# Implied semaphore waits left out of TensorE's stream, and GpSimd's query rotation tied to the state update

### What is the reference?

```python
def _cosformer(x, Wq, bq, Wk, bk, Wv, bv, Wo, bo):
    Q = (x @ Wq + bq).reshape(Bsz, Tlen, H, dh)
    ...
    Qp, Kp = jax.nn.relu(Q), jax.nn.relu(K)
    Qc, Qs = (Qp * cosw, Qp * sinw)
    Kc, Ks = (Kp * cosw, Kp * sinw)
    ...
    def step(carry, inp):
        S_cos = S_cos + kc[..., :, None] * v[..., None, :]
        S_sin = S_sin + ks_[..., :, None] * v[..., None, :]
        z_cos = z_cos + kc
        z_sin = z_sin + ks_
        num = jnp.einsum('bhi,bhij->bhj', qc, S_cos) + jnp.einsum('bhi,bhij->bhj', qs, S_sin)
        den = jnp.sum(qc * z_cos + qs * z_sin, axis=-1)
        den = jnp.maximum(den, 1e-06)[..., None]
        return ((S_cos, S_sin, z_cos, z_sin), num / den)
    ...
    return out @ Wo + bo
# layer 0's experts, on the slots of each expert:
h = jax.nn.silu(jnp.einsum('ecd,edh->ech', disp, W1)) * jnp.einsum('ecd,edh->ech', disp, W2)
out = jnp.einsum('ech,ehd->ecd', h, W3)
```

### Which lines change?

TensorE's program loses waits that an earlier wait of its own, or the producer's order, already implies: in the experts' blocks, ahead of queries, keys, turned outputs, state part, update, projection, turned tiles and logits. The four waits for bank 1 become the last reader alone, handed on in a list. GpSimd's rotation gets a wait more: the queries of step i are rotated when `update_tensor(i - 1)` is done (`c_U`), which stands behind `inter_tensor(i - 2)` in TensorE's program. No instruction that computes is added, removed or moved.

```diff
@@ experts_tensor
-                pe.wait_ge(S["e_ws"], NB * e + m + 1)
-                pe.wait_ge(S["e_xT"], e + 2 if e else half + 1)
+                if half == 0:
+                    pe.wait_ge(S["e_ws"], NB * e + m + 1)
+                if n == 0 or (e == 0 and n == 1):
+                    pe.wait_ge(S["e_xT"], e + 2 if e else half + 1)
@@ keys_tensor
-            pe.wait_ge(S["c_hl"], n // G4 + 2)
+            if i % 8 == 0:
+                pe.wait_ge(S["c_hl"], n // G4 + 2)
             pe.wait_ge(S["c_Va"], i)
@@
-    def keys_turned1(self, i, xadd, h1, h3, lg):
+    def bank1_read(self, before):
+        for name, value in before:
+            self.pe.wait_ge(self.S[name], value)
+
+    def keys_turned1(self, i, before):
         pe, S = self.pe, self.S
         pe.wait_ge(S["c_Kr"], i + 1)
-        pe.wait_ge(S["c_KTc"], i)
-        self.bank1_read(xadd, h1, h3, lg)
+        self.bank1_read(before)
...
-    def bank1_read(self, xadd, h1, h3, lg):
-        pe, S = self.pe, self.S
-        pe.wait_ge(S["c_x"], xadd)
-        pe.wait_ge(S["c_h1"], h1 + 1)
-        pe.wait_ge(S["c_h3"], h3)
-        pe.wait_ge(S["c_lg"], lg)
-
-    def queries_block(self, m, j, scores):
+    def queries_block(self, m, j):
...
-        pe.wait_ge(S["c_hl"], m + 2)
-        pe.wait_ge(S["c_Qp"], 8 * (m + 1) + j)
-        pe.wait_ge(S["c_Sm"], scores)
+        if j == 0:
+            pe.wait_ge(S["c_hl"], m + 2)
@@ outputs_turned
         pe.wait_ge(S["c_On"], i + 1)
-        pe.wait_ge(S["c_Sm"], i + 1)
@@ inter_tensor
-        pe.wait_ge(S["c_On"], i)
         pe.wait_ge(S["c_Qr"], i + 1)
@@ update_tensor
-        pe.wait_ge(S["c_Kr"], i + 1)
         pe.wait_ge(S["c_Vr"], i + 1)
-        pe.wait_ge(S["c_state"], 2 * i)
         pe.wait_ge(S["c_Sm"], max(0, i))
@@
-    def output1_tensor(self, n, h1, h3, lg):
+    def output1_tensor(self, n, before):
         pe, S, b = self.pe, self.S, n // TB
         pe.wait_ge(S["c_OTc"], 2 * n + 2)
-        pe.wait_ge(S["c_KTc"], min(2 * NT, 2 * n + 4))
-        pe.wait_ge(S["c_Wog"], b + 1)
-        self.bank1_read(n, h1, h3, lg)
+        if n % TB == 0:
+            pe.wait_ge(S["c_Wog"], b + 1)
+        self.bank1_read(before)
@@ tiles_turned (logits_tensor likewise)
         pe.wait_ge(S[sem], m + 1 + (sem == "c_xn1"))
-        pe.wait_ge(S["c_KTc"], KT)
-        self.bank1_read(xadd, h1, h3, lg)
+        self.bank1_read(before)
@@ l1_tensor: the last reader of bank 1 is handed on
+        bank1 = [("c_h1", 2)]
...
-                self.keys_turned1(i + 1, xadd, h1, h3, lg)
+                self.keys_turned1(i + 1, bank1)
+                bank1 = [("c_KTc", i + 2)]
...
-                self.output1_tensor((i - 2) // 2, h1, h3, lg)
-                xadd += 1
-                lg += with_logits
+                n, logits = (i - 2) // 2, []
+                if i % 8 == 0 and i >= 16:
+                    self.logits_tensor(i // 8 - 2, bank1)
+                    bank1, logits = [], [("c_lg", i // 8 - 1)]
+                self.output1_tensor(n, bank1)
+                bank1 = [("c_x", n + 1)] + logits
@@ first_queries
-        pe.wait_ge(S["c_hl"], h + 1)
+        if j == 0:
+            pe.wait_ge(S["c_hl"], h + 1)
@@ queries_gpsimd
         g.wait_ge(S["c_Qp"], 8 * (i // 8 + 1) + 4 * (h + 1))
         g.wait_ge(S["c_inter"], max(0, i - 1))
+        g.wait_ge(S["c_U"], i)
```

More of the change, by code:

```diff
@@ L1544, in output1_tensor, with tiles_turned @@
         ins.then_inc(S["c_Y"], 1)
-    def tiles_turned(self, xn, sem, m, KT, xadd, h1, h3, lg):
+    def tiles_turned(self, xn, sem, m, before):
         pe, S = self.pe, self.S
         pe.wait_ge(S[sem], m + 1 + (sem == "c_xn1"))
-        pe.wait_ge(S["c_KTc"], KT)
-        self.bank1_read(xadd, h1, h3, lg)
+        self.bank1_read(before)
         for t in range(G4):
@@ L1554, in tiles_turned, with logits_tensor @@
         ins.then_inc(S["c_xT" + sem[-1]], 1)
-    def logits_tensor(self, m, xadd, KT):
+    def logits_tensor(self, m, before):
         pe, S = self.pe, self.S
         pe.wait_ge(S["c_h3"], m + 1)
-        pe.wait_ge(S["c_x"], xadd)
-        pe.wait_ge(S["c_KTc"], KT)
+        self.bank1_read(before)
         for t in range(G4):
@@ L1572, in l1_tensor @@
         known = lambda i: 0 <= i < steps
-        xadd = h1 = h3 = lg = 0
         pe.wait_ge(S["c_setup"], 4)
@@ L1579, in l1_tensor @@
         self.first_turned(1)
-        h1 += 1
         for j in range(4, 8):
@@ L1588, in l1_tensor @@
             if 0 <= i and i // 8 + 1 < NGRP:
-                self.queries_block(i // 8 + 1, i % 8, i)
+                self.queries_block(i // 8 + 1, i % 8)
             if known(i - 1):
@@ L1600, in l1_tensor @@
                 m = i // 8 + 2
-                self.tiles_turned(self.xn1, "c_xn1", m, min(steps, i + 2), xadd, h1, h3, lg)
-                h1 += 1
+                self.tiles_turned(self.xn1, "c_xn1", m, bank1)
+                bank1 = [("c_h1", m + 2)]
             if known(i) and i % 8 == 7 and i >= 8:
                 m = i // 8 - 1
-                self.tiles_turned(self.xn1, "c_xn3", m, min(steps, i + 2), xadd, h1, h3, lg)
-                h3 += 1
+                self.tiles_turned(self.xn1, "c_xn3", m, bank1)
+                bank1 = [("c_h3", m + 1)]
             if i >= 2 and i % 2 == 0:
-                with_logits = i % 8 == 0 and i >= 16
-                if with_logits:
-                    self.logits_tensor(i // 8 - 2, (i - 2) // 2, min(steps, i + 2))
-                self.output1_tensor((i - 2) // 2, h1, h3, lg)
-                xadd += 1
-                lg += with_logits
+                n, logits = (i - 2) // 2, []
[4 more added lines that the diff above has]
+                bank1 = [("c_x", n + 1)] + logits
             if known(i + 1):
@@ L2143, in moe_tensor @@
         self.gate_up_tensor(0, 1)
-        self.logits_tensor(NGRP - 2, NT - 1, steps)
-        self.output1_tensor(NT - 1, NGRP, NGRP - 1, NGRP - 2)
+        self.logits_tensor(NGRP - 2, [("c_h3", NGRP - 1)])
+        self.output1_tensor(NT - 1, [])
         pe.wait_ge(S["c_OTc"], steps)
@@ L2153, in moe_tensor @@
         self.gate_up_tensor(0, 4)
-        self.tiles_turned(self.xn1, "c_xn3", NGRP - 1, steps, NT, NGRP, NGRP - 1, NGRP - 1)
+        self.tiles_turned(self.xn1, "c_xn3", NGRP - 1, [("c_x", NT), ("c_lg", NGRP - 1)])
         self.comb_tensor(1)
@@ L2162, in moe_tensor @@
                     if gi == 1:
-                        self.logits_tensor(NGRP - 1, NT, steps)
+                        self.logits_tensor(NGRP - 1, [("c_h3", NGRP)])
                         pe.wait_ge(S["m_ct"], 2)
```

### Where does the old version spend its time?

One profiled execution on the slowest core, in us unless ns is written; L12 is line 12 of the kernel. 1 busy time (PEld: TensorE's weight loads), 2 busy tenths in 40 slices (PEclk: granted clock), 3 DMA queues, 4 the chain that ended last, 5 costly groups with the idle time before them and its releaser, 6 DMA issues.

```text
span 951.4 us, 33132 instructions
## 1 busy us (share of the span) xinstructions
PE 850.4 (89%) x13750; PEld 716.7 (75%) x13750; DVE 651.1 (68%) x1731; ACT 439.6 (46%) x953; POOL 386.1 (41%) x397
## 2 busy tenths in 40 slices
PE   6799975699985889889999999999999988799998
PEld 5577754699974677778878788888788877677676
DVE  7778773656625645655787977887868778466754
ACT  5465532543336535436465564563654543242321
POOL 6247777044452542544546345555423433100000
PEclk9999985799997999999999999999999999999999
DMA  9632100543211000000100001000000000000000
GB/s 294 206 116 91 37 22 7 168 120 118 83 48 56 24 3 3 25 3 3 47 4 26 3 3 48 3 3 6 4 3 4 3 3 3 2 12 12 23 23 23
DMA packets 47939, 40.13 MB, mean 42 GB/s; under 512 B 3601, under 2 KB 42784, under 8 KB 47408
## 3 DMA queue, kind: packets, MB, share of 16 engines
q1 hardware_dynamic: 44320, 32.84, 11.3%
q0 software_dynamic: 3328, 5.16, 1.7%
q10 hardware_dynamic: 144, 0.02, 0.0%
HBM read 23.90 MB, written 15.84 MB: 42 GB/s over the span
## 4 chain that ended last, share of the span: by engine, by line
PE 72%; DVE 15%; issue 7%; ACT 2%; DMA 2%; POOL 1%; SPq 0%; ACTq 0%; DVEq 0%; POOLq 0%
PE psum L1417 9%; PE psum L1542 7%; PE psum L1515 6%; PE psum L1491 5%; PE psum L1127 5%; PE psum L2095 4%; PE psum L1471 4%; PE psum L2128 4%; PE psum L1445 3%; PE psum L1457 3%; PE psum L1152 3%; PE psum L1427 3%; PE psum L1530 3%; PE psum L421 1%; DVE sb_a_o L1933 1%
## 5 line engine op out<-in xcount | busy, mean ns | idle before, releaser
L2020 POOL TENSOR_TENSOR sb_a_qr<-sb_h,sb_a_csq 128x512 f32<-128x512 f32 x64 | 80.2, 1274 | 132.6 <-PE psum L1491 132.6
L2020 POOL TENSOR_TENSOR sb_a_qr<-sb_a_qp,sb_a_csq 128x512 f32<-128x512 f32 (+1 forms) x64 | 71.6, 1140 | 130.0 <-PE psum L1491 130.0
L1417 PE MATMUL psum<-sb_wkv,sb_a_hs 128*128 128x512 f32 x384 | 121.9, 425 | 2.7 <-DVE sb_a_kb L1882 1.2
L1654 ACT ACTIVATE sb_a_vr<-sb_a_va,sb_consts 128x520 f32<-128x520 f32 x128 | 86.4, 726 | 4.3 <-DVE sb_a_va L1889 3.6
L1515 PE MATMUL psum<-sb_a_vr,sb_a_kb 64*64 64x130 f32 x1920 | 74.3, 280 | 3.9 <-issue 3.9
L1491 PE MATMUL psum<-sb_a_mid,sb_a_qr 64*64 64x65 f32 x2048 | 71.6, 218 | 7.0 <-issue 7.0
L1542 PE MATMUL psum<-sb_a_wo,sb_a_ot 128*128 128x128 f32 x512 | 68.5, 287 | 7.6 <-issue 7.2
L282 POOL DMA_INDIRECT disp<-sb_h,sb_slot x64 | 64.6, 1009 | 21.8 <-issue 16.8
L1417 PEld LDWEIGHTS psum<-sb_wkv,sb_a_hs 128*128 128x128 f32 x384 | 62.4, 189 | 13.7 <-issue 2.2
L1631 ACT ACTIVATE sb_h<-psum,sb_cols 128x512 f32<-128x512 f32 x32 | 22.0, 688 | 107.2 <-PE psum L1445 107.2
L1542 PEld LDWEIGHTS psum<-sb_a_wo,sb_a_ot 128*128 128x128 f32 x512 | 62.1, 197 | 12.0 <-issue 10.5
(11 more groups left out here) (285 smaller groups left out, 2014.2 us busy)
## 6 DMA issues: line engine op xcount, KB each, us to landing
sb_e_w<-in_w SPq DMA_DIRECT2D x24, 256.0 KB, 3.0
chosen<-sb_empty SPq DMA_DIRECT2D x8, 512.0 KB, 6.2
sb_a_g<-chosen SPq DMA_DIRECT2D x12, 256.0 KB, 3.2
disp<-sb_empty SPq DMA_DIRECT2D x4, 650.0 KB, 9.8
sb_e_x<-disp SPq DMA_DIRECT2D x7, 325.0 KB, 4.9
sb_a_wo<-in_wo SPq DMA_DIRECT2D x4, 512.0 KB, 5.0
out<-sb_x SPq DMA_DIRECT2D x7, 256.0 KB, 2.3
sb_x<-in_x SPq DMA_DIRECT2D x3, 512.0 KB, 7.8
```

The lines of the kernel that those rows point to most:

```text
L1417: ins = pe.matmul(self.bank[0], hs[:, part, at:at + P], self.Wkv[ws][:, h, w], start=(k == 0), stop=(k == 2))
L1654: ins = act.activation(self.Vr[i % 2][:, :, k, :], self.Va[i % 3][:], ACT.Copy, scale=self.c[("cos1", "sin1")[k]][:, n:n + 1])
L2020: ins = g.tensor_tensor(self.Qr[i % 2][:, k, :, t], qp, rows(self.csQ[:, k, c * P + t.start:(c + 1) * P], PH), ALU.mult)
```

### How long did it take before?

| | |
|---|---|
| median of 3 runs | 956.86 us (953.17 to 958.09) |
| profiled execution, its own time | 952.66 us |
| its span | 951.4 us |
| TensorE busy (weight loads) | 850.4 us, 89% (716.7 us) |
| VectorE, ScalarE, GpSimd busy | 651.1, 439.6, 386.1 us |
| chain that ended last | PE 72%, DVE 15%, issue 7%, ACT 2%, DMA 2%, POOL 1% |
| mean granted clock of TensorE | 0.966 |

### What happened to the run time?

Run time went down by 3.8%.

The kernel after takes 919.62 us (median of 4, 916.82 to 922.89), the kernel before 956.25 us (median of 4 with the run beside it): ratio 0.962, 95% interval 0.958 to 0.967, 37 us faster. Layer 1's steps take up more of the span than the 340 to 780 us named above: they lie between 304.2 and 826.1 us before (521.8 us) and between 304.8 and 796.3 us after (491.5 us). What lies outside them takes 0.5 us more than before, so the whole difference of the spans is in the steps.

What follows compares the result with a forecast made beforehand. TensorE's instruction stream was taken to bound layer 1's attention. From 956.86 us, 4 us for the waits' issue in the steps, 0.5 us for experts and first queries and 4 us for the rotation came off: 948.4 us, range 940 to 957.

Steps and rivals of the forecast that it cites:

- The chain of waits through a step holds nothing but its matmul groups: Layer 1's attention, 345 to 700 us: only TensorE's matmul groups make up a step's chain; TensorE busy 335.46 of 355.00 us.
- The bound itself: TensorE's instruction stream bounds layer 1's attention; at most 19.5 us can be won in 345 to 700 us beside shorter groups.
- The waits' own issue, 4 us and under 1 us in experts and first queries: Fewer TensorE waits save 0.04 to 0.08 us a step where short matmuls empty the queue, about 4 us over 64 steps.
- The first half of that argument: Satisfied waits behind streaming matmuls cost nothing visible: four transposes take 0.44 us behind six waits or three.
- The rotation, 4 us: Rotating behind the update frees VectorE's small SBUF operations (1.29 and 1.21 us), winning 4 of TensorE's 7.4 us waiting for outputs.
- The strongest way to the other side: Later rotation pushes GpSimd's mixing into next step's VectorE operations, 1.2 us in some 12 steps; waits give nothing: 962 us.

### Why was the prediction wrong?

The forecast was 948.4 us, 8.4 us less than before; measured were 919.62 us, 37 us less.

**The main cause** is one that the prediction didn't have. TensorE reads its program in blocks of 256 instructions, and the kernel before stalled at the edge of many blocks, since the next one wasn't there: 23.0 us in layer 1's steps, at instruction numbers that are all 193 to 195 modulo 256. Leaving out 450 semaphore instructions moved the edges against the steps, and 2.9 us of stalls were left. With the waits left out and the rotation where it was, the kernel took 931.52 us, so this is the larger part of the gain. The place of the edges is the cause, and not the number of instructions: with 100 satisfied waits added to the kernel before, in idle time ahead of the steps, it took 940.96 us in place of 957.22; with 80 added to the new kernel it took 963.54 us in place of 919.62; with 256 added, a whole block, the steps took 490.2 us as against 491.5.

**"The chain of waits through a step holds nothing but its matmul groups"** was read from one stretch, 503 to 520 us, where no edge stalls. This is the step that failed. The same view of 340 to 430 us has eleven pieces of "issue" over 0.1 us, up to 2.41 us long, and the list of TensorE's waits had 20.2 us under that name beside the 7.4 us of waits for VectorE's outputs that the prediction took up. ("issue" is time in which TensorE waited for nothing that the profile shows.) The prediction even worked out that 19.5 us were idle in 345 to 700 us, and then took up, beside some 4 us for the issue of waits, only the part that another engine had caused. The bound itself held for that stretch: 18.3 of its 19.5 us went.

**The waits' own issue, 4 us and under 1 us in experts and first queries.** This term was worth nothing that shows. What lies outside the steps took 429.5 us before and 430.1 us after. Undisturbed steps take the same time with five to seven semaphore instructions fewer (6.29 and 6.29 us, 8.20 and 8.22 us), and the gap from the state part to the projection, from which I had estimated it, is 204 ns in both kernels, so the waits have no part in it. The first half of that argument, that a satisfied wait behind streaming matmuls costs nothing visible, held for all places in the steps. Where TensorE has nothing queued, such waits do cost: 0.106 us each, in a row of 256 ahead of the steps.

**The rotation, 4 us.** The mechanism was right in each link: VectorE's two small operations beside the rotation fell from 1.29 and 1.21 us to 0.23 each, the operation that reads PSUM kept 0.69 us, nothing waited for the later rotation. The Trainium skill, page "SBUF — State Buffer", section "Who interferes with whom", says that a VectorE instruction with two SBUF inputs contends with a GpSimd instruction that reads SBUF, and one with a single SBUF input outside the 2-port modes doesn't; the trace agrees, 1.29 us beside the rotation for two SBUF inputs against 0.69 us beside it for PSUM and one input. The size was off, and it isn't one number: with the block stalls present the rotation alone gave 2.6 us (954.28 us, ratio 0.997), without them about 12 us (931.52 without the new wait, 919.62 with it). The likely reason is that VectorE catches up while TensorE stands still at an edge, so that one delay hides the other: TensorE waited 10.6 us for late outputs in the kernel before, and 15.8 us with the stalls gone and the rotation not moved. Beside that, with the rotation alone 17.1 us of the steps ran at TensorE's lower clock (1.2 GHz), for 6.8 us before. How much each of the two took from the gain isn't shown.

**The strongest way to the other side**, GpSimd's mixing pushed into the next step's VectorE operations: it didn't come. The router's operations over 0.5 us fell from 53 to 13 of 163. Its price wasn't worked out either: 1.2 us in some 12 steps are 14 us and give 971 us, and the prediction doesn't say what is gained elsewhere to come to 962 us.

**In sum**, for the profiled executions, layer 1's steps went from 521.8 to 491.5 us, 30.3 us less: 20.1 us of idle time at block edges, 4.3 us ahead of the turned outputs; of the rest, 2.6 us lie at the same edges too, where a start came late but a long matmul still ran (by the distances of starts the edges' excess fell from 26.3 to 3.6 us, 22.7 us), and some 3 us I didn't sort. The medians differ by 37 us, 7 us more than the profiled executions. Executions of either kernel are longer where TensorE's mean granted clock is lower (before: 958.42 us at 0.960, 950.95 us at 0.969; after: 922.89 us at 0.963, 916.82 us at 0.968). The profiled one of before has a high clock for that kernel (952.66 us at 0.966), and that of after a low one (922.89 us at 0.963, its other three 0.963, 0.968 and 0.970). That agrees with the sign of those 7 us; their size isn't shown.

**What stays open** is what sets when a block's transfer begins. It isn't a fixed place in the block before: in the kernel before, TensorE's matmuls were just at the last edge at one transfer's start (741.9 us), and at the last instruction ahead of the next edge at another's (349.4 us). Edges in or just behind the stretches of short matmuls (scores, state part, update) stalled most, where 256 instructions are used up in about 3.5 us; but in the kernel before the edge at 369.5 us stalled too, 7 us behind the last one, since its transfer began only 2.6 us ahead of it. Which waits or queue fillings hold the transfer back wasn't tried.

### What carries over to other kernels?

Where the profile of a kernel with one nearly full engine shows idle time under "issue", number that engine's instructions and look at the numbers modulo 256. If they agree, as they did here, instruction blocks are the first suspect, and a change of the instruction count ahead of a loop can move the stalls, for better or worse, by more than the change itself may be worth (here from -16 to +44 us by satisfied waits alone). So a result of an edit to such an engine's program has to be split by a control that pads the count back, before it is credited to the edit. Two delays that overlap can't be priced one by one: the rotation's place was worth 2.6 us with the stalls and about 12 us without them.

### What did the runs show of the hardware that I had not expected?

- A block of 256 TensorE instructions (one 16,384-byte transfer) can be late in straight-line code: after a stall TensorE went on 2.2 us or more after the transfer's start, 2.45 us in the median. The Trainium skill, page "Runtime: NRT & Kernel Launch", section "Instruction fetch mechanics", has the refill in 16 KiB blocks of 256 instructions, and the trace agrees, with stalls 256 apart; it says that crossing a boundary costs "one DMA tail-bump, mostly hidden", and here the measurement decides otherwise: up to 2.4 us for one edge, 23.0 us in all before the change and 32.5 us with 80 waits added to the new kernel.
- Satisfied semaphore instructions of TensorE are recorded with 0.051 us each, follow each other at 0.106 us, and cost nothing that shows between matmul groups that keep TensorE supplied.
- TensorE's clock can fall right behind a stall: with the rotation alone moved, the granted clock was 0.50 (1.2 GHz) from 333.2, 353.7 and 374.3 us on, each time behind a stall of 2.0 us or more, and 17.1 us of the steps ran at that level, for 6.8 us in the kernel before. Behind another stall of 2.0 us, at 392.1 us, it stayed at 1.00.
